# Decoder layer: mask add on VectorE, maxima subtracted on GpSimd, two normalisations on ScalarE

## What was changed

VectorE adds the mask to the scores as it moves them from PSUM to SBUF (sc_sb), and takes the maxima from there. GpSimd subtracts the maxima. The matmuls with the mask go away, and each score matmul starts its own PSUM region. x1 and x2 are now made by ScalarE as rstd * r + shift, and GpSimd makes shift = -mean * rstd as a third step of its root. New semaphores are left out of the diff.

```diff
@@ -144,9 +144,9 @@
         qkt = [sb(f"qkt{n}", [P, 2 * P]) for n in range(2)]
         kbd = [sb(f"kbd{n}", [P, 2, HG, S]) for n in range(2)]
         vz = [sb(f"vz{n}", [P, 2 * CG, 3 * 2 * PD]) for n in range(2)]
-        ident_bf = sb("ident_bf", [P, P], BF16)
-        mb = [sb(f"mb{n}", [P, S], BF16) for n in range(2)]
-        sc_max = sb("sc_max", [P, HEADS])
+        mb = [sb(f"mb{n}", [P, S]) for n in range(2)]
+        sc_max = [sb(f"sc_max{n}", [P, HEADS]) for n in range(2)]
+        sc_sb = [sb(f"sc_sb{n}", [P, HEADS, S]) for n in range(2)]
         sd_sb = [sb(f"sd_sb{n}", [P, HEADS, S]) for n in range(2)]
         pbt = sb("pbt", [P, HEADS * S])
         ao_inv = sb("ao_inv", [P, P])
@@ -161,6 +161,8 @@
         half_neg = sb("half_neg", [P, 1])
         ve1 = sb("ve1", [P, 1])
         ve2 = sb("ve2", [P, 1])
+        shift1 = sb("shift1", [P, 1])
+        shift2 = sb("shift2", [P, 1])
 
 
         tri_bf = sb("tri_bf", [P, P], BF16)
@@ -413,7 +417,7 @@
         CONSTS = 3 * 16
         PROJ = 9 * 16
         WEIGHTS = E * 4 * 16
-        SETUP = 5
+        SETUP = 4
 
         @block.tensor
         def _(pe):
@@ -431,7 +435,7 @@
                         mm = nc.tensor.matmul(ps_sc[n * S:(n + 1) * S, cols],
                                               qkt[q.place][rows, n * S:(n + 1) * S],
                                               kbd[q.place][rows, n].rearrange("p h k -> p (h k)"),
-                                              start=False, stop=(g % 2 == 1), tile_position=(g * 32, n * S))
+                                              start=True, stop=True, tile_position=(g * 32, n * S))
                 return mm
 
             def rank(lo, hi):
@@ -451,7 +455,7 @@
             def slot(a, p, q, r, w, c):
                 if c and isinstance(c.index, int) and c.index == NT_EARLY:
 
-                    pe.wait_ge(sd_ready, NT)
+                    pe.wait_ge(sc_masked, NT)
                     pe.wait_ge(pool_ones, 1)
                     pe.wait_ge(setup_done, SETUP)
                     rank(0, NT_EARLY)
@@ -470,15 +474,8 @@
                 if q:
                     if isinstance(q.index, int) and q.index == 0:
                         pe.wait_ge(setup_done, SETUP)
-                    pe.wait_ge(mb_ready, q.done)
-                    wait_before(pe, sd_ready, q)
-                    for n in range(2):
-                        keep = mb[q.place][:, :].unsqueeze(1).to_broadcast([P, HEADS // 2, S])
-                        mm = nc.tensor.matmul(ps_sc[:, n * BANK:(n + 1) * BANK], ident_bf[:, :], keep, start=True,
-                                              stop=False)
-                    mm.then_inc(mask_set, 1)
+                    wait_before(pe, sc_masked, q)
                     pe.wait_ge(kbd_ready, q.index * 2 + 2)
-                    pe.wait_ge(mask_set, q.done)
                     score_rows(q, (0, 2)).then_inc(sc_half, 1)
                 if p:
                     if isinstance(p.index, int) and p.index == 0:
@@ -630,6 +627,12 @@
         @block.scalar
         def _(act):
             def slot(a, p, q, r, w, c):
+                if p:
+                    wait_before(act, x1t_ready, p, 2)
+                    wait_before(act, x1b_ready, p, 2)
+                    act.wait_ge(shift1_ready, p.done)
+                    nc.scalar.activation(x1[p.place][:, :], r1[:, :], ACT.Identity, bias=shift1[:, :],
+                                         scale=rstd1[:, 0:1]).then_inc(x1_ready, 1)
                 if a:
                     act.wait_ge(nmax_ready, a.done)
                     wait_before(act, pt_ready, a)
@@ -671,6 +674,13 @@
                             vz[q.place][rows, :, :].rearrange("p a (g c) -> p a g c", g=2)[:, :, :, m * HD:(m + 1) * HD],
                             ps_v[rows, :].rearrange("p (n g j d) -> p n j g d", n=2, g=2, d=HD))
                     cp.then_inc(v_copied, 1)
+                if w:
+                    if not (isinstance(w.group, int) and w.group == 0):
+                        act.wait_ge(x2_stored[w.place], w.group * 16)
+                    wait_before(act, x2t_ready, w, 2)
+                    act.wait_ge(shift2_ready, w.done)
+                    nc.scalar.activation(x2[w.place][:, :], r2[:, :], ACT.Identity, bias=shift2[:, :],
+                                         scale=rstd2[:, 0:1]).then_inc(x2_ready, 1)
                 if p:
                     if isinstance(p.index, int) and p.index == 0:
                         act.wait_ge(consts_in, CONSTS)
@@ -747,38 +757,31 @@
                 if a:
                     dve.wait_ge(s_scaled, a.done)
                     nc.vector.tensor_scalar(s_nmax[:, :], s_max[:, :], -1.0, None, ALU.mult).then_inc(nmax_ready, 1)
-                if p:
-                    wait_before(dve, x1t_ready, p, 2)
-                    wait_before(dve, x1b_ready, p, 2)
-                    dve.wait_ge(rstd1_ready, p.done)
-                    nc.vector.tensor_scalar(x1[p.place][:, :], r1[:, :], mv1[:, 0:1], rstd1[:, 0:1], ALU.subtract,
-                                            ALU.mult).then_inc(x1_ready, 1)
                 if p and isinstance(p.index, int) and p.index == 0:
 
                     dve.wait_ge(consts_in, CONSTS)
                     for n in range(2):
                         cp = nc.vector.memset(vz[n][:, :, :], 0.0)
                     cp.then_inc(setup_done, 1)
-                    nc.vector.tensor_copy(ident_bf[:, :], ident).then_inc(setup_done, 1)
                     nc.vector.tensor_copy(vals[:, :, 0:2], cst[:, C_TOK:C_TOK + 2 * NT].rearrange(
                         "p (t v) -> p t v", v=2)).then_inc(setup_done, 1)
                     nc.vector.tensor_copy(tri_bf[:, :], cst[:, C_TRI:C_TRI + P]).then_inc(setup_done, 1)
                     nc.vector.memset(chosen_bf[:, NT_EARLY:, :], 0.0).then_inc(setup_done, 1)
                 if q:
                     dve.wait_ge(sc_ready, q.done)
-                    nc.vector.tensor_reduce(sc_max[:, :], ps_sc[:, :].rearrange("p (h k) -> p h k", k=S), AX.X,
+                    dve.wait_ge(mb_ready, q.done)
+                    wait_before(dve, sd_ready, q, 2)
+                    nc.vector.tensor_tensor(sc_sb[q.place][:, :, :], ps_sc[:, :].rearrange("p (h k) -> p h k", k=S),
+                                            spread(mb[q.place][:, :], 1, [P, HEADS, S]), ALU.add).then_inc(sc_masked, 1)
+                    dve.wait_ge(sc_masked, q.done)
+                    nc.vector.tensor_reduce(sc_max[q.place][:, :], sc_sb[q.place][:, :, :], AX.X,
                                             ALU.max).then_inc(scmax_ready, 1)
                 if w:
                     dve.wait_ge(wo_ready, w.done)
+                    wait_before(dve, x2_ready, w)
                     nc.vector.tensor_tensor(r2[:, :], ps_wo, x1b[:, bass.ts(w.index, D)], ALU.add).then_inc(r2_ready, 1)
                     dve.wait_ge(r2_ready, w.done)
                     nc.vector.bn_stats(st2[:, :], r2[:, :]).then_inc(st2_ready, 1)
-                if q:
-                    dve.wait_ge(scmax_ready, q.done)
-                    if not (isinstance(q.index, int) and q.index < 2):
-                        dve.wait_ge(bt_ready, q.index * 2 - 2)
-                    nc.vector.tensor_tensor(sd_sb[q.place][:, :, :], ps_sc[:, :].rearrange("p (h k) -> p h k", k=S),
-                                            spread(sc_max[:, :], 2, [P, HEADS, S]), ALU.subtract).then_inc(sd_ready, 1)
                 if w:
                     dve.wait_ge(st2_ready, w.done)
                     carry(dve, dve_passed)
@@ -796,18 +799,12 @@
                     dve.wait_ge(log_ready, c.done)
                     nc.vector.tensor_tensor(logits[:, bass.ds(c.index, 1), :].rearrange("p t e -> p (t e)"), ps_log,
                                             r_b[:, :], ALU.add).then_inc(log_copied, 1)
-                if w:
-                    if not (isinstance(w.group, int) and w.group == 0):
-                        dve.wait_ge(x2_stored[w.place], w.group * 16)
-                    wait_before(dve, x2t_ready, w, 2)
-                    dve.wait_ge(rstd2_ready, w.done)
-                    nc.vector.tensor_scalar(x2[w.place][:, :], r2[:, :], mv2[:, 0:1], rstd2[:, 0:1], ALU.subtract,
-                                            ALU.mult).then_inc(x2_ready, 1)
                 if a:
                     dve.wait_ge(p_ready, a.done)
                     nc.vector.reciprocal(p_inv[:, :], p_sum[:, :]).then_inc(pinv_ready, 1)
                     dve.wait_ge(pinv_ready, a.done)
                     dve.wait_ge(o_ready, a.done)
+                    wait_before(dve, x1_ready, a)
                     nc.vector.scalar_tensor_tensor(out=r1[:, :], in0=ps_o, scalar=p_inv[:, 0:1],
                                                    in1=xk[a.place][:, :], op0=ALU.mult, op1=ALU.add).then_inc(r1_ready, 1)
                     dve.wait_ge(r1_ready, a.done)
@@ -983,19 +980,24 @@
 
         @block.gpsimd
         def _(pool):
```

(26 more changed lines are left out.)

## The computation

```python
qk = jnp.einsum('bsd,btd->bst', x, k) * scale[:, None, :]
x1 = _layernorm(x + jax.nn.softmax(qk, axis=-1) @ v)
qh, kh = _rope(heads(x1 @ Wq)), _rope(heads(ctx @ Wk))
score = jnp.einsum('nhqd,nhkd->nhqk', qh, kh) / math.sqrt(HEAD_DIM)
score = jnp.where(mask == 0, -10000.0, score)
attn = jax.nn.softmax(score, axis=-1)
x2 = _layernorm(x1 + jnp.einsum('nhqk,nkhd->nqhd', attn, vh) @ Wo + bo)
top1 = jnp.argmax(softmax(x2 @ router_W + router_b))
out = _layernorm(x2 + gate * (relu(x2 @ W1[top1] + b1[top1]) @ W2[top1] + b2[top1]))

def _layernorm(x, eps=1e-05):
    return (x - mean(x)) / jnp.sqrt(var(x) + eps)
```

## The kernel as it stood

| what | value |
|---|---|
| median of 3 runs | 245.22 us (244.29 to 245.82) |
| profiled execution, its own time | 245.21 us |
| its span | 243.3 us |
| PE / DVE / ACT / POOL busy | 203.0 / 175.3 / 116.2 / 99.8 us |
| of that in 75 to 110 us of the span | PE 34.05, DVE 29.35, ACT 19.12, POOL 12.39 us of 35 |
| mean granted TensorE clock | 0.956 |
| the chain that ended last | PE 45%, issue 14%, DVE 14%, DMA 9%, POOL 8%, ACT 3% of the span |

### Profiler output for the unedited kernel

How to read it: one execution, slowest core, us unless ns; L and a number is a source line. 1 busy time by engine, 2 the same in 40 slices (tenths; PEclk the granted TensorE clock), 3 DMA queues, 4 the chain that set the end, 5 groups by cost and what they waited for, 6 DMA issues and landing times.

```text
span 243.3 us, 7174 instructions
## 1 busy us (share of the span) xinstructions
PE 203.0 (83%) x2221; PEld 148.0 (61%) x2221; DVE 175.3 (72%) x522; ACT 116.2 (48%) x327; POOL 99.8 (41%) x166
## 2 busy tenths in 40 slices
PE   6898889999999999999999997841359999996930
PEld 2364468667747756856765764531319999885920
DVE  0176677888978888888888877557916999875960
ACT  2225355566445545645645533300018988664810
POOL 0033333243343334324225330210667677777770
PEclk9999999999999999999999999995599999999985
DMA  5832777764221221231120000000012111122200
GB/s 153 239 93 78 212 214 188 232 170 136 85 69 35 81 75 44 64 87 47 53 88 11 27 3 11 11 13 11 3 32 53 44 44 40 43 57 46 57 23 0
DMA packets 22055, 18.07 MB, mean 74 GB/s; under 512 B 6663, under 2 KB 16908, under 8 KB 22032
## 3 DMA queue, kind: packets, MB, share of 16 engines
q1 hardware_dynamic: 20560, 15.23, 22.1%
q0 software_dynamic: 1472, 2.56, 4.5%
HBM read 15.68 MB, written 2.56 MB: 75 GB/s over the span
## 4 chain that ended last, share of the span: by engine, by line
PE 45%; issue 14%; DVE 14%; DMA 9%; POOL 8%; ACT 3%; SPq 3%; DVEq 1%; ACTq 0%; POOLq 0%
PE ps_sc L431 6%; PE ps_s L465 4%; DMA out<-res,to_row 4%; DMA scale_bc<-in_x_scale 3%; PE ps_pt L554 3%; PE ps_sc L602 3%; PE ps_bt L546 3%; SPq L363 3%; PE ps_p L489 3%; PE ps_bt L518 2%; PE ps_pt L525 2%; PE ps_p L532 2%; POOL rstd L991 2%; PE ps_vl L511 2%; PE ps_bt L565 2%
## 5 line engine op out<-in xcount | busy, mean ns | idle before, releaser
L989 POOL TENSOR_SCALAR ve<-mv 128x1 f32<-128x1 f32 x32 | 6.1, 190 | 86.0 <-DVE mv L785 53.9
L637 ACT ACTIVATE p_sb<-s_sb,s_nmax 128x512 f32<-128x512 f32 x16 | 11.6, 722 | 32.7 <-DVE s_nmax L749 32.6
L602 PE MATMUL ps_sc<-w_sb,ht_sb 128*128 x184 | 24.8, 278 | 2.2 <-issue 2.1
L1019 POOL DMA_INDIRECT xs<-x_rows,from_row x23 | 22.5, 979 | 10.1 <-issue 4.9
L769 DVE TENSOR_REDUCE sc_max<-ps_sc 128x16 f32<-128x1024 f32 x16 | 19.6, 1224 | 9.7 <-PE ps_sc L431 9.7
L1028 POOL DMA_INDIRECT out<-res,to_row x23 | 23.1, 1005 | 7.8 <-issue 4.8
L681 ACT ACTIVATE kbd<-qkt,cst 128x128 f32<-128x128 f32 x64 | 20.4, 389 | 10.9 <-POOL qkt L1012 10.9
L431 PE MATMUL ps_sc<-kbd,qkt 32*64 32x256 f32 x256 | 21.1, 398 | 4.1 <-ACT kbd L681 2.1
L602 PEld LDWEIGHTS ps_sc<-w_sb,ht_sb 128*128 128x128 f32 x184 | 22.4, 192 | 3.2 <-issue 3.2
L658 ACT ACTIVATE pbt<-ps_bt 128x512 f32<-128x512 f32 x32 | 17.4, 595 | 10.8 <-PE ps_bt L546 10.8
L699 ACT COPY near<-near_sb 128x644 f32 x23 | 16.8, 728 | 8.5 <-DVE xb L944 8.4
(11 more groups left out here) (133 smaller groups left out, 463.1 us busy)
## 6 DMA issues: line engine op xcount, KB each, us to landing
scale_bc<-in_x_scale SPq DMA_DIRECT2D x32, 128.0 KB, 3.0
near_sb<-in_w SPq DMA_DIRECT2D x8, 256.0 KB, 3.0
w_sb<-in_w SPq DMA_DIRECT2D x8, 256.0 KB, 4.3
xt<-in_x_t SPq DMA_DIRECT2D x16, 64.0 KB, 2.0
xk<-in_x_tok SPq DMA_DIRECT2D x16, 64.0 KB, 2.0
ct<-in_ctx_t SPq DMA_DIRECT2D x16, 64.0 KB, 1.9
x_rows<-x SPq DMA_DIRECT2D x16, 64.0 KB, 1.6
mk<-in_mask SPq DMA_DIRECT2D x16, 32.0 KB, 1.9
```

What stands on the lines that cost most here:

```text
L602: mm = nc.tensor.matmul(ps_y[y.place % 2], ht_sb[y.place % 2][:, f * P:(f + 1) * P], w2_sb[:, bass.ds(expert * (FB * D) + f * D, D)], star ...
L1019: pool.indirect_dma_start(xs[j.place][:, :], None, x2_dram, bass.IndirectOffsetOnAxis(from_row[:, j.index:j.index + 1], 0)).then_inc(xs_in ...
```

## A guess before measuring

It took GpSimd's order to decide, with TensorE and VectorE nearly full: masks' saving lost waiting for x1, no gain or +1 us over sixteen slots, about +1 us in the drain. Forecast 246.8 us, range 239.5 to 253.

## Measured

Change in run time: +4.0%.

The changed kernel took 255.38 us (median of 4 runs, 254.38 to 256.23) against 245.52 us for the kernel before on the same chip: a ratio of 1.040, 95% interval 1.033 to 1.047. The profiled execution has a span of 254.4 us where before had 243.3.

The account below looks back on a forecast made before the run.

Parts of the forecast that it names:

- slots of 8.7 to 8.8 us: Sixteen slots: expected at 8.7 to 8.8 us each, no gain or +1 us over all sixteen.
- a later x1: GpSimd to ScalarE: qkt's start to x1's end 4.95 us instead of 4.0, so x1 comes 1.2 us later.
- qkt's delay: GpSimd: qkt itself 0.25 us later, behind x2's shift.
- VectorE's two passes stay two: VectorE over 1024 scores: still two passes, the add at 1.21 us and the maximum near 1.22 us.
- its way from scores to rope hardly shortens: VectorE: scores to rope hardly shorter, since add and maximum run back to back ahead of rope.
- a third step of 0.25 us: GpSimd: each root gets a third step, about 0.25 us with its handover.
- a subtraction of 2.4 us: GpSimd: subtraction over 1024 columns estimated at 2.4 us, behind qkt and ahead of the next x1's root.
- TensorE waiting for it: TensorE waits for x1 to transpose it, and spends the masks' 0.6 us waiting.
- the drain at 1 us more: Drain: about +1 us, where the 1.2 us longer subtraction is exposed.
- The mask matmuls' 0.59 us a slot: TensorE: loses two mask matmuls ahead of the scores, 0.59 us a slot, but spends that time waiting for x1.
- the other way that the prediction named: Slots: TensorE's queue was the true limit, 0.4 us a slot kept, 6.4 us over sixteen, so 239 us; no separate chance.

Follow-up runs that it names:

- the normalisations' part alone: Kernel before with only x1 and x2 moved to ScalarE and three-step roots; masks, maxima and subtraction as before: 246.18 us, ratio 0.996.

## Looking back

### Why the prediction was wrong

The prediction was 246.8 us with a range of 239.5 to 253, slots of 8.7 to 8.8 us where before had 8.7, and a drain (from the last qkt to the last logits) longer by 1 us. Measured were 255.38 us (ratio 1.040), ordinary slots of 8.96 us against 8.64, a drain longer by 2.2 us and some stretches at half of TensorE's clock.

The main cause is the order in which the moved work was put into the engines' queues, not the work. With all of it left on the engines that the change chose, and only three places in the queues changed (r2 and its statistics between the mask add and the maximum; the third step of x2's root behind qkt, with x2 behind kbd; the subtraction behind the next x1's root), the kernel took 241.35 us against 246.15 for the kernel before beside it, and a slot 8.22 us. The queues keep their order in the trace: r2's input was ready when TensorE's projection ended at 95.85 us, and r2 began at 96.59, as the maximum in front of it ran from 95.46. The Trainium skill (PSUM — Partial Sum Buffer, section Engine vs sequencer instructions) says that the queues of ScalarE, VectorE and GpSimd are strictly first in, first out. The trace agrees.

The step of the prediction that failed is that it put the new order at nothing beyond a later x1: it followed qkt's delay and the subtraction to x1 alone, and gave r2's new place no term. The runs showed two loops in its place, one through r2 and TensorE's transposes, one through the third step, qkt and the scores.

Point by point:

- The prediction said that VectorE's two passes stay two, and that its way from scores to rope hardly shortens. This came true: the passes took 1.22 us each, and rope began 3.33 us after the first of them began (94.20 to 97.53), before 3.25 (89.43 to 92.68). What failed is that r2 was left out. Before, r2 ran between the passes; the change puts both passes ahead of it. TensorE's transposes of sd_sb overwrite the PSUM that r2 reads, so they wait for r2, and the loop scores, add, maximum, r2, transposes, sums, scores closes at 8.8 us. With the scores' part of the change alone (add on VectorE, subtraction on GpSimd, x1 and x2 still on VectorE) the kernel had a ratio of 1.016 and slots of 8.81 us; with r2 put back between the passes, nothing else changed, 0.987 and 8.44 us. In the whole change this wait was short, 1.3 us over eight slots where the scores' part alone had 5.6, most likely because the next loop is the longer one there.
- The prediction gave each root a third step of 0.25 us. It cost 0.48 us from the root's first step to qkt (0.81 to 1.29 us). The prediction had qkt later by it, and followed that to x1 only. But qkt also leads through kbd to the scores, the add, the maximum, r2 and x2's root again, a loop of 9.0 us (add at 85.20, next add at 94.20). r2's new place does not lengthen this one: x2's root began 3.56 us after the first pass began (94.20 to 97.76), before 3.53 (89.43 to 92.96). With this one step moved behind qkt, and x2 behind kbd, the ratio fell from 1.040 to 1.014 and the slot from 8.96 to 8.80 us. There r2's place is likely what holds the slot; that part is read from the trace and was not run alone. With the normalisations' part alone the third step was there too, and the slots were 8.69 us: the price of the step depends on what else stands in the loops.
- The prediction had a subtraction of 2.4 us, x1 later by 1.2 us and TensorE waiting for it. The direction is right and the size was off: the subtraction took 1.91 us, x1 on ScalarE 0.49 instead of 0.35, and the way from qkt to x1 4.5 us instead of 4.95, against 4.0 before. TensorE did wait for x1. Yet the wait did not set the slot: with the subtraction moved behind x1's root the wait was gone and the ordinary slots stayed at 8.95 us.
- The prediction put the drain at 1 us more, for a subtraction longer by 1.2 us. The subtraction was longer by 0.7 us and the drain by 2.2. TensorE's granted clock was 0.60 and 0.54 in two stretches of the drain, from 158 to 166 us, where the kernel before had 1.00 from 145 to 161 us; how much of the 2.2 us comes from that was not measured.
- The mask matmuls' 0.59 us a slot were indeed not kept as a gain. They became waits of TensorE for x1 and for kbd. So the other way that the prediction named, x1 within TensorE's slack and 0.4 us kept in each slot, did not come.
- The clock had no term in the sum. TensorE, which now waits for x1 and for kbd in most slots, was granted 0.57 from 28 to 36 us and from 104 to 108 us, where the kernel before had 1.00. The clock has two levels, 1.2 and 2.4 GHz, and 0.57 is a stretch mostly at the lower. Ahead of the fall at 104 us TensorE had waited 0.66 us for x1, no longer than in slots that kept 1.00. The slot around 105 us took 10.3 us, 1.35 more than its neighbours. With two small matmuls in TensorE's waits the clock held at 1.00 up to 156 us, but the slots grew to 9.23 us and the kernel took 257.47 us, so the filled waits kept the clock, and its share of the time is not measured by itself. The Trainium skill (TensorE: Matmul & The Clock Gate, section HAM oscillation — how this bites in real kernels) tells of a kernel whose waits for DMA let the clock fall again and again. The trace agrees in part: the clock fell in the kernel with the waits and held when they were filled, but most slots with the same waits kept it.

The span grew by 11.1 us. Of that, 3.9 us are the twelve slots at 8.96 us instead of 8.64; another 1.3 us are the one slot of 10.3 us, 3.1 us the first three gaps, 2.2 us the drain and 0.6 us the two ends. The parts with a low clock in them, the slot of 10.3 us, the first three gaps and the drain, hold 6.6 us. So more of the loss lies there than in the steady slots; order and clock were not separated in it. The same edit that took the third step out of the loop also brought the first three gaps back to 23.9 us, at a clock of 1.00.

The parts of the change do not add up. The normalisations' part alone, with masks and maxima as before, had a ratio of 0.996 (0.992 to 1.001); the scores' part alone 1.016; both together 1.040. And r2's better place, worth 2.9 points in the scores' part alone, made the whole change worse, 1.052: there x1 comes late behind the subtraction and the roots' third steps, so the projection that r2 needs is late too, and VectorE stood still ahead of r2 (6.4 us over eight slots) with the maximum behind it. In that kernel x1 ended 0.3 to 0.5 us after the mask add began. In the two kernels in which r2's place paid, x1 ended at most 0.1 us after it (the scores' part alone) or about 1 us ahead of it (the three orders together). How much of the gain of the three orders together belongs to which of them, beyond these runs, stays open.

### What to carry to other kernels

Where engines pass tiles around with little slack, price the loops and not the engines: follow each operation that the change moves to the tile it releases, back to itself, and ask what now stands in front of it in its queue. When one long operation is split into two, or a short one is put in front of another, look at the operation that used to stand between or behind, and at what waits for it. A single order undone can mislead, as here r2's: test it together with whatever feeds it.

### What was unexpected of the hardware

- ScalarE takes 0.49 us for a 128x128 normalisation with scale and bias from SBUF, where VectorE took 0.35 us alone and 0.65 us when GpSimd's qkt ran at the same time; qkt took 0.73 us in both kernels.
- The maximum over 1024 columns took 1.220 us from SBUF and 1.225 us from PSUM.
- A third step of one column on GpSimd is 0.27 us by itself and 0.48 us with its handover of 0.21 us, more than the 0.19 us of the root's first step.
- TensorE was granted a clock of 0.57 in two stretches of the changed kernel's slots (28 to 36 and 104 to 108 us) and 1.00 in the slots between, though TensorE waited 0.66 us for x1 in slots there too, as long as ahead of the fall at 104 us.
